# Routing in the last batch: the half batches one after the other instead of side by side

## The diff under test

In the last batch only, PE, ACT and VectorE take the two half batches in another order. PE turns, computes logits and ranks for the first half before it turns the second. ACT copies the turned first half before it normalizes the second. VectorE adds, shifts and modulates the first half, then adds and shifts the second, chooses for the first, modulates the second, computes the first half's positions, and only then chooses for the second and computes its positions. The loops' bodies become functions (`shifts`, `modulate`, `positions`, `normalize`, `keep_h`); batches 0 to 2 keep their order. GpSimd's and SyncE's programs are the same as before.

```diff
@@ tensor, body(it, more)
+                if not more:
+                    for r in range(2):
+                        pe.wait_ge(S["h2_ready"], 2 * it + (r + 1))
+                        turn(h2[r], gen[r], S["hT_ps"])
+                        logits(it, r)
+                        rank(it, r)
+                    return
                 for r in range(2):
                     pe.wait_ge(S["h2_ready"], 2 * it + (r + 1))
                     turn(h2[r], gen[r], S["hT_ps"])
-                    if more and r == 0:
+                    if r == 0:
                         turn_o(it + 1, 1, (2,))
                 logits(it, 0)
...
@@ scalar
-                for r in range(2):
+                def normalize(r):
                     act.wait_ge(S["shift_ready"], 2 * it + r + 1)
...
-                for r in range(2):
+                def keep_h(r):
                     act.wait_ge(S["hT_ps"], 2 * it + r + 1)
                     act.activation(hT[r][:].rearrange("p c t -> p (c t)"), gen[r][:], ACT.Copy).then_inc(S["hT_ready"], 1)
+                if it < B - 1:
+                    for r in range(2):
+                        normalize(r)
+                    for r in range(2):
+                        keep_h(r)
+                else:
+                    for r in range(2):
+                        normalize(r)
+                        keep_h(r)
...
@@ vector, body(it, more, st)
+                if not more:
+                    add(it, 0, st)
+                    shifts(0)
+                    modulate(0)
+                    add(it, 1, st)
+                    shifts(1)
+                    choose(it, 0, st)
+                    modulate(1)
+                    positions(0)
+                    choose(it, 1, st)
+                    positions(1)
+                    return
```

More of the change, by code:

```diff
@@ L965, in body @@
                     turn(h2[r], gen[r], S["hT_ps"])
-                    if more and r == 0:
+                    if r == 0:
                         turn_o(it + 1, 1, (2,))
                 logits(it, 0)
-                if more:
-                    turn_o(it + 1, 1, (3,))
+                turn_o(it + 1, 1, (3,))
                 logits(it, 1)
@@ L1096, in body, with shifts @@
                     dve.tensor_tensor(anf, D[r][:], rs[r][:].rearrange("p (f o) -> p f o", o=1).broadcast_to(heads), ALU.mult).then_inc(S["an_ready"], 1)
[L1097 to L1103, removed]
+                def shifts(r):
                     n = 2 * it + r
@@ L1106, in body, with modulate @@
                     dve.scalar_tensor_tensor(shift[r][:], mv[r][:, :, 0], -1.0, rstd[r][:], ALU.mult, ALU.mult).then_inc(S["shift_ready"], 1)
-                if more:
-                    join(it + 1, 1, (0,), st)
-                for r in range(2):
+                def modulate(r):
                     n = 2 * it + r
@@ L1114, in body, with positions @@
                     dve.tensor_tensor(h2[r][:, :, 0:E], tmp[r][:], modb[:, 1:2, :].broadcast_to(wide), ALU.add).then_inc(S["h2_ready"], 1)
[L1115 to L1121, removed]
+                def positions(r):
                     n = 2 * it + r
@@ L1133, in body @@
                     st.done(dve.memset(carry[:], 0.0))
+                if not more:
[10 more added lines that the diff above has]
+                    return
+                join(it + 1, 0, (0, 1), st)
+                add(it, 0, st)
+                join(it + 1, 0, (2, 3), st)
+                add(it, 1, st)
+                for r in range(2):
+                    shifts(r)
+                join(it + 1, 1, (0,), st)
+                for r in range(2):
+                    modulate(r)
+                join(it + 1, 1, (1, 2), st)
+                choose(it, 0, st)
+                join(it + 1, 1, (3,), st)
+                choose(it, 1, st)
+                for r in range(2):
+                    positions(r)
             first = Steps(dve, S["v_step"])
```

## The program it belongs to

```python
mod = (_silu(c) @ wmod).reshape(4, 6, 1, -1)
sa, ca, ga, sb, cb, gb = (mod[:, i] for i in range(6))
...
h = _layernorm(x) * (1 + ca) + sa
x = x + ga * attn(h)                      # normed over each head, times subln_w, then Wo
h = _layernorm(x) * (1 + cb) + sb
logits = h @ router_w.T                   # 8 experts
top_vals, top_idx = top_k(logits, 2)
top_w = softmax(top_vals)
y = square(relu(h @ w1[e])) @ w2[e]       # for each chosen expert e
x = x + gb * (top_w[0] * y[first] + top_w[1] * y[second])
```

## Where the time went without the edit

| | |
|---|---|
| time, median of 3 runs | 1963.13 us (1959.75 to 1965.91) |
| profiled execution, its time | 1962.49 us |
| its span | 1960.7 us |
| busy PE, DVE, ACT, POOL | 88%, 80%, 72%, 19% |
| last batch, first sum with x to last send's start | 1556.55 to 1605.20 us of the span |
| granted PE clock in 1556 to 1574, 1574 to 1585, 1585 to 1610, 1622 to 1700 us | 0.77, 0.50, 0.50, 1.00 |

### Its profile

The page is one execution under the profiler, slowest core; times in us unless marked ns, Lnnn a source line. Parts: engine busy times, 40 slices in busy tenths (PEclk is TensorE's granted clock), DMA queues, the critical chain, the costliest instruction groups (busy, mean ns, idle before and its releaser), DMA issues. The chain is left out here.

```text
span 1960.7 us, 41448 instructions
## 1 busy us (share of the span) xinstructions
PE 1726.6 (88%) x15392; PEld 738.8 (38%) x15393; DVE 1576.9 (80%) x2306; ACT 1404.0 (72%) x2685; POOL 365.9 (19%) x591
## 2 busy tenths in 40 slices
PE   7799999999999999999999999998566539999991
PEld 4342222222222222222222222222455438888880
DVE  6589999999999999999999999992888634444446
ACT  4558999999999999999999999996212114444440
POOL 7650100101101010010110101000033332222220
PEclk9899999999999999999999999999877659999995
DMA  7662231221422112122112221101744122222217
GB/s 216 190 182 64 54 52 35 45 52 38 130 45 46 45 39 51 35 45 50 40 45 44 46 45 38 31 13 56 275 159 159 55 77 65 64 63 63 65 55 260
DMA packets 106595, 153.48 MB, mean 78 GB/s; under 512 B 23344, under 2 KB 72629, under 8 KB 106425
## 3 DMA queue, kind: packets, MB, share of 16 engines
q1 hardware_dynamic: 95672, 130.12, 25.2%
q0 software_dynamic: 6528, 16.89, 2.5%
q10 hardware_dynamic: 4224, 4.19, 0.6%
HBM read 90.32 MB, written 61.08 MB: 77 GB/s over the span
## 5 line engine op out<-in xcount | busy, mean ns | idle before, releaser
L591 DVE TENSOR_REDUCE a_negmax<-a_mps 128x1 f32<-128x1024 f32 x1024 | 1174.2, 1216 | 87.5 <-PE a_mps L449 86.8
L739 ACT ACTIVATE a_p<-a_ring 128x512 f32<-128x512 f32 x2048 | 1105.3, 598 | 58.4 <-PE a_ring L471 43.4
L484 PE MATMUL a_ring<-a_p,a_v 128*32 128x256 f32 x8192 | 654.4, 391 | 18.9 <-ACT a_oT L704 18.9
L471 PE MATMUL a_ring<-a_q,a_k 51*128 51x512 bf16 x2048 | 636.1, 383 | 11.3 <-DMA a_q<-a_mparts 6.3
L449 PE MATMUL a_mps<-a_k,a_q 48*128 48x512 bf16 x2048 | 628.6, 383 | 12.4 <-DMA a_v<-v_quads 9.6
L484 PEld LDWEIGHTS a_ring<-a_p,a_v 128*32 128x32 f32 x8192 | 163.4, 108 | 426.4 <-issue 246.2
L471 PEld LDWEIGHTS a_ring<-a_q,a_k 51*128 51x128 bf16 x2048 | 127.4, 93 | 466.1 <-ACT a_p L739 397.9
L383 POOL TENSOR_TENSOR a_mparts<-a_mrow,a_unit 16x128 bf16<-16x128 f32 x64 | 28.6, 446 | 1061.8 <-ACT a_mrow L696 1061.8
L1354 DVE TENSOR_SCALAR e_relu<-e_hps 128x512 f32<-128x512 f32 x73 | 50.5, 691 | 143.6 <-PE e_hps L1286 143.6
L1286 PE MATMUL e_hps<-e_xT,e_w 128*128 128x128 f32 x1168 | 148.7, 281 | 14.4 <-issue 13.1
L1286 PEld LDWEIGHTS e_hps<-e_xT,e_w 128*128 128x128 f32 x1168 | 137.6, 193 | 37.1 <-issue 33.1
(11 more groups left out here) (191 smaller groups left out, 1219.4 us busy)
## 6 DMA issues: line engine op xcount, KB each, us to landing
o_quads<-a_oT SPq DMA_DIRECT2D x32, 512.0 KB, 2.7
a_k<-k_parts SPq DMA_DIRECT2D x384, 32.0 KB
a_q<-q_parts SPq DMA_DIRECT2D x384, 32.0 KB
m_o<-o_quads SPq DMA_DIRECT2D x6, 2048.0 KB, 11.2
e_x<-x_rows SPq DMA_DIRECT2D x76, 129.5 KB, 2.1
v_quads<-p_vaug SPq DMA_DIRECT2D x8, 1024.0 KB, 5.8
a_v<-v_quads SPq DMA_DIRECT2D x32, 256.0 KB
c_yk<-y_pairs SPq DMA_DIRECT2D x8, 1024.0 KB, 7.8
```

The costliest lines, as they stand in the source:

```text
L471: pe.matmul(eps[e % 3][:], ks[q % NBUF][rows, f // 2, u % ST * P:(u % ST + 1) * P], qs[q % NBUF][rows, u // ST, f // 2, :], start=True, st ...
L484: last = pe.matmul(ops[32 * f:32 * f + VW, cols], vs[q % NBUF][:, i, (f // 2) * VW:(f // 2 + 1) * VW], probs[u % NPROB][:, f, cols], start ...
L591: dve.tensor_reduce(negmax[m % NMAX][:, col:col + 1], mps[i % 2][:], AX.X, ALU.max, negate=True).then_inc(mtaken[i % 2], 1)
L739: act.activation(probs[w % NPROB][:, f, :], eps[e % 3][:], ACT.Exp).then_inc(edone, 1)
```

## Measured

The edit hardly moved the run time (-0.16%).

The changed kernel takes 1959.87 us (median of 11 runs, 1958.49 to 1963.85) against 1963.42 us for the kernel before (1959.75 to 1967.52). The ratio is 0.9984, with a 95% interval of 0.9977 to 0.9992: 3.1 us faster, 1.6 to 4.5. The forecast was 1958.1 us in a range of 1954.5 to 1961.8.

What follows compares the result with a forecast made beforehand. GpSimd's sends, last at the barrier before the experts' first load, were taken as the bound. An expected gain of 4.4 to 5.4 us, 5.0 in the sum, gave 1963.13 - 5.0 = 1958.1 us, range 1954.5 to 1961.8.

Steps and rivals of the forecast that it cites:

- That GpSimd bounds the end of the stage: At the barrier before the experts' first load GpSimd arrives last, with sixteen sends at about 1.27 us; no work is removed.
- First half about 6 us earlier: In the last batch, the first half's positions come at 1579.1 us, some 6 us earlier; its eight sends end by 1589.8.
- Second half 5.4 us earlier: GpSimd starts the last batch's second half at 1590.5 us, not 1595.95, set by the chain of PE, ACT and VectorE.
- The counts 3.4 us later: The count, after both halves' positions, moves from 1587.1 to about 1590.5 us; SyncE's zero-row stores then end near 1601.5.
- SyncE arrives 1.1 us behind GpSimd: Before the experts' load, SyncE finishes at 1604.3 us against GpSimd's last landing near 1603.2, perhaps taking back about 1 us.
- The slower outcome: Second half, tables and zero rows reach the barrier some 2 us later than GpSimd did: 1965 us; slower given 0.04.

## Looking back

### Why the prediction was right, and which step of it was not

**The main cause.** The experts' first load stands behind a barrier, and the last to arrive there is GpSimd with its sixteen indirect sends, one every 1.27 us or so. The new order hands GpSimd the first half batch's positions 6.37 us earlier and the second half's 5.27 us earlier, counted from the last batch's first sum with x. So its last send ends at 44.31 us instead of 49.61, the experts' first load starts 3.51 us earlier (53.37 against 56.88), and the kernel goes from 1963.42 to 1959.87 us, ratio 0.9984 (0.9977 to 0.9992). The remaining 1.79 us of GpSimd's gain are lost because its last send lands 4.2 us after its start instead of 2.5. GpSimd waits for that landing and then runs 5.29 us of DRAIN before it joins the barrier, in every trace, so it is still the last there.

What delays the landing is most likely the zero rows that SyncE stores. They wait for the counts, the counts for the second half's positions, and so they now travel beside the last sends. The traces of all six kernels, in the order of when the last zero row landed:

| kernel | last zero row lands, us from the last send's start | last send lands, us from its start | last send's end to the experts' load, us |
|---|---|---|---|
| before, zero rows split over SyncE's and ScalarE's queues | -7.0 | 2.5 | 7.32 |
| only the early steps of the first half put ahead | -3.7 | 2.4 | 7.24 |
| before | -3.6 | 2.5 | 7.27 |
| changed, zero rows split over the two queues | +1.2 | 2.7 | 7.55 |
| only the last steps of the first half put ahead | +2.5 | 2.9 | 7.71 |
| changed | +4.7 | 4.2 | 9.06 |

The third column less the second is 4.8 to 4.9 us in each. So the landing accounts for the whole of what is given back; that the zero rows cause it is argued from the order of the rows, as no run took them away.

- *That GpSimd bounds the end of the stage, and that no work is removed but the start of the sends moves:* right, and more so than was predicted, as it still does in the changed kernel. VectorE is busy 25.83 us in this stretch against 25.78, and GpSimd 19.07 against 19.52; only idle time went.
- *First half about 6 us earlier:* right, 6.37 us. The chain was counted step by step from the old order's durations (shift, normalize, modulate, turn, copy, logits, choice, rank), and the durations held: the turn of `h2` 1.97 us, logits of one half 3.58 (3.41 assumed), rank 2.3.
- *Second half 5.4 us earlier, bound by the chain through PE, ACT and VectorE and no longer by the sends of the first half:* right, 5.27 us. GpSimd now idles 1.56 us for the second half's positions.
- *The counts 3.4 us later, since they come behind the second half's positions:* right, SyncE's stores start 3.57 us later.
- *SyncE arrives 1.1 us behind GpSimd and may take back about 1 us, 5.0 us gained in the sum:* this step failed. SyncE did come when it was forecast, 48.3 us from the first sum with x against 47.75, and GpSimd's last send had landed 0.7 us earlier. But the prediction compared SyncE with that landing, and left out the 5.29 us of DRAIN that GpSimd runs behind it in the kernel before as well. SyncE then stands 4.9 us at the barrier; to cost anything by itself it would have had to come about that much later. What took 1.79 us back was the landing of GpSimd's last send, which the sum took as unchanged. Its arithmetic did not hold together either: 5.4 us less 1.1 is 4.3, and the sum kept 5.0. So 5.3 - 1.8 = 3.5 us came out where 5.0 was forecast, and that the forecast allowed for a loss here at all was luck. On landing, the Trainium skill's "Perfetto Trace Analysis", section "DMA Instruction — HWDGE (DVE, Sync)", says that the profiler's bar of a DMA that SyncE issues ends when the sequencer is free again and that the completion can come much later when the target is HBM; the trace agrees for SyncE's stores of zero rows, with bars of 0.33 us and a median of 3.2 us from issue to landing.
- *The slower outcome, with the second half strung out so far that tables and zero rows arrive 2 us later than GpSimd did:* this did not happen. The second half's positions came about 3.6 us later than before (from 30.5 to 34.1 us), but GpSimd had not been able to take them before 39.4 us anyway.

Neither part of the new order brings the gain alone. With only rank and positions of the first half put ahead, the load started 1.45 us earlier than before (kernel 1962.58 us against 1963.33, a difference within the noise). With only its addition, scaling and logits put ahead, it started 0.38 us later, and the kernel took 1964.86 us (ratio 1.0011, 1.0002 to 1.0020). The gain needs the first half to be ahead all the way to its positions: a head start of 4.4 us at the shift was gone by the first send where the first half had to wait for the second.

With four of the eight zero-row stores issued from ScalarE's queue the changed kernel took 1958.35 us, and the load started at 51.86 us, 1.51 us earlier still, with GpSimd's sends at the same times. The same move in the kernel before changed nothing (1963.24 us against 1963.33).

Not tried: the changed kernel without the zero rows, or with them held back until the last send has landed. Either would show whether they alone delay the sends, and the first what the whole 1.79 us is worth. Also open is why the sends beside the zero rows took up to 5.3 us to land in one kernel and no more than 2.9 in another. Each kernel has one profiled execution.

### What to carry to other kernels

Where a slow, serial sender closes a stage, give it its first piece early; put one half ahead through every step up to the hand-over, as a head start ends at the first step that waits for the other half. The whole has to be ready later for that, so follow what depends on the whole (here counts and zero rows) down to its landing, and ask beside which other transfers it now travels. A route that ends ahead of the barrier can still cost time, if its transfers delay the landing that the last engine waits for. Before an engine is called last at a barrier, look at what every engine runs between its last work and the barrier. The cheap next step is to get the other transfers out of the way of the last sends, here by issuing them from two queues, which brings nothing where they have landed before the last send starts.

### What the runs showed of the hardware

GpSimd's DRAIN at the end of the block took 5.29 us in all six traces, with its sends landed before it; that of SyncE took 7 ns.

An indirect send landed 2.5 to 3.3 us after its start in the first half of the changed kernel, where no zero rows travelled, and 4.2 to 4.4 us in its last four sends, where they did. With the zero rows coming from two queues at once, sends took up to 5.3 us to land.

A PE gap that is cut short does not by itself keep the clock up. In the windows of the changed kernel (window: us, busy time and instructions of each engine, granted clock, DMA share, GB/s) PE idles only 3.70 us between the second application of Wo and the turn of the first `h2`, not 8.08 us as before. The granted clock is still 0.98 in that gap, but 0.50 (1.2 of 2.4 GHz) in the turn, as before, and the turn takes 1.97 us in both:

```profile
1562.70:1566.40 3.70, 3.70 (x16) 2.95 (x16) 1.42 (x10) 0.94 (x2) 1.69 (x5) 1.00 0.00 0
1566.40:1570.10 3.70, 0.01 (x1) 0.00 (x0) 2.50 (x3) 1.14 (x3) 0.00 (x0) 0.98 0.00 0
1570.10:1572.10 2.00, 1.97 (x8) 1.57 (x8) 1.97 (x4) 0.00 (x0) 0.00 (x0) 0.50 0.00 0
```

The gap and the turn in the kernel before:

```profile
1562.20:1570.28 8.08, 0.02 (x1) 0.00 (x0) 5.90 (x16) 4.04 (x8) 1.01 (x1) 0.72 0.00 0
1570.28:1572.25 1.97, 1.97 (x8) 1.57 (x8) 1.94 (x2) 0.00 (x0) 0.00 (x0) 0.50 0.00 0
```

In the kernel before, the logits of both halves ran back to back for 6.83 us at a granted clock of 0.50:

```profile
1574.44:1581.27 6.83, 6.83 (x34) 6.83 (x33) 2.43 (x24) 1.02 (x1) 0.00 (x0) 0.50 0.00 0
```

The Trainium skill's "TensorE: Matmul & The Clock Gate", Part 1, says that the lower level is the default and that activity of the engine releases it; the measurement differs here, with PE busy for the whole 6.83 us and the clock still at 0.50. The turn and the logits run at the lower level in both kernels, so the new order neither won nor lost clock for them.
